# A transformer layer on eight cores: two-part rotary tables, the V projection moved ahead of Q/K, an affine moved from ScalarE to VectorE

## The diff under test

The rotary tables get a second, bfloat16 part that holds what float32 rounding lost, and each bank's rotary gets two more multiplies and two more adds with them. The new tables lie where the V weights lay, so the V projection goes ahead of the Q and K projections and the tables are loaded behind it. The affine 2x-1 of the weight conversion goes from ScalarE's activation to a VectorE tensor_scalar.

```diff
--- before.py
+++ after.py
@@ -155,10 +155,11 @@
     cos = np.cos(ang)
     sin = np.sin(ang)
     sgn = np.where(np.arange(128) % 2 == 0, -1.0, 1.0)[:, None]
-    c["Cq"] = (0.125 * cos).astype(np.float32)
-    c["Sq"] = (0.125 * sgn * sin).astype(np.float32)
-    c["Ck"] = cos.astype(np.float32)
-    c["Sk"] = (sgn * sin).astype(np.float32)
+    for nm, exact in (("Cq", 0.125 * cos), ("Sq", 0.125 * sgn * sin),
+                      ("Ck", cos), ("Sk", sgn * sin)):
+        hi = exact.astype(np.float32)
+        c[nm] = hi
+        c[nm + "l"] = (exact - hi.astype(np.float64)).astype(BFD)
     tq = np.arange(128)[:, None]
     cw = np.arange(384)[None, :]
     valid = (cw > tq + 6) & (cw <= tq + 256)
@@ -175,6 +176,8 @@
     ("ident_f32", (128, 128), F32), ("ident_bf", (128, 128), BF16),
     ("Cq", (128, 2048), F32), ("Sq", (128, 2048), F32),
     ("Ck", (128, 2048), F32), ("Sk", (128, 2048), F32),
+    ("Cql", (128, 2048), BF16), ("Sql", (128, 2048), BF16),
+    ("Ckl", (128, 2048), BF16), ("Skl", (128, 2048), BF16),
     ("maskT", (128, 384), F32), ("ones_bf", (128, 1), BF16),
     ("neg1", (128, 1), F32),
     ("onesc2", (1, 128), F32), ("one11", (1, 1), F32),
@@ -261,6 +264,8 @@
     sb_sqd = r4("sqdump", [128, 1024], F32, 12288)
     sb_wqb = [r4(f"wqkbf{i}", [128, 1024], BF16, 16384 + i * 2048) for i in range(2)]
     sb_wvb = r4("wv_bf", [128, 8192], BF16, 20480)
+    sb_lot = {nm: r4(nm + "l", [128, 2048], BF16, 20480 + i * 4096)
+              for i, nm in enumerate(("Cq", "Sq", "Ck", "Sk"))}
     sb_wvs = r4("wv_st", [128, 1024], F32, 36864)
     sb_swp = [r4("swp", [128, 512], F32, 40960),
               r4("swp1", [128, 512], F32, 36864)]
@@ -282,6 +287,7 @@
     B = _Buf
     b_const = B("const")
     b_cs = B("cs_tables")
+    b_cslo = B("cs_lo")
     b_sca = B("sca")
     b_sb2 = B("sb2")
     b_xb = [B(f"xb{i}") for i in range(2)]
@@ -341,9 +347,13 @@
 
     sb_konst = dict(ident_f32=sb_idf, ident_bf=sb_idb, Cq=sb_Cq, Sq=sb_Sq,
                     Ck=sb_Ck, Sk=sb_Sk, maskT=sb_mask, ones_bf=sb_1bf,
-                    neg1=sb_neg1, onesc2=sb_oc2, one11=sb_one11, onesc1=sb_oc1)
+                    neg1=sb_neg1, onesc2=sb_oc2, one11=sb_one11, onesc1=sb_oc1,
+                    Cql=sb_lot["Cq"], Sql=sb_lot["Sq"], Ckl=sb_lot["Ck"],
+                    Skl=sb_lot["Sk"])
 
     def ldconst(name):
+        if name.endswith("l") and name != "maskT":
+            return
         buf = b_cs if name[0] in "CS" and name != "maskT" else b_const
         dma("sync", sb_konst[name][:], dconst[name].ap(),
             pwrites=(buf,), tag=f"ld_{name}")
@@ -432,6 +442,27 @@
                    tag=f"tpev{t}_{g}")
     b_wqs[1].absorb([b_sqd])
 
+    for tt in range(NTT):
+        for og in range(2):
+            bank = psf[4 + ((tt * 2 + og) % 2)]
+            bb = b_psf[4 + ((tt * 2 + og) % 2)]
+            for kc in range(8):
+                mm(bank[:, 0:512],
+                   sb_xn[:, kc * 2048 + tt * 128: kc * 2048 + tt * 128 + 128],
+                   sb_wvb[:, kc * 1024 + og * 512: kc * 1024 + og * 512 + 512],
+                   kc == 0, kc == 7,
+                   reads=(b_xnf[kc][tt // 4], b_wvb),
+                   writes=(bb,) if kc == 0 else (), pwrites=(bb,) if kc else (),
+                   tag=f"v{tt}_{og}_{kc}")
+            dst = sb_vt[:, tt * 1024 + og * 512: tt * 1024 + og * 512 + 512]
+            sch.op("scalar", lambda e, d=dst, bank=bank: e.copy(d, bank[:, 0:512]),
+                   reads=(bb,), pwrites=(b_vt[tt],), tag=f"vev{tt}_{og}")
+
+    b_cslo.absorb([b_wvb])
+    for nm in ("Cq", "Sq", "Ck", "Sk"):
+        dma("sync", sb_lot[nm][:], dconst[nm + "l"].ap(), pwrites=(b_cslo,),
+            tag=f"ld_{nm}l")
+
     swmask = []
     for i in range(16):
         swmask += [2 * i + 1, 2 * i]
@@ -446,6 +477,8 @@
                    reads=(bstg,), writes=(bwb,), tag=f"cwqk{m}")
         isq = m < 8
         ctab, stab = (sb_Cq, sb_Sq) if isq else (sb_Ck, sb_Sk)
+        ctabl = sb_lot["Cq" if isq else "Ck"]
+        stabl = sb_lot["Sq" if isq else "Sk"]
         dstt = sb_q if isq else sb_k
         bdst = b_q[m] if isq else b_k[m - 8]
         chunk = m if isq else m - 8
@@ -465,32 +498,28 @@
             sch.op("vector", lambda e, bank=bank, swp=swp: e.stream_shuffle(
                 swp[:], bank[:, 0:512], swmask),
                    reads=(bb,), writes=(bswp,), tag=f"rp_sh{m}_{nt}")
+            sch.op("vector", lambda e, stabl=stabl, cs=cs, swp=swp, tr1=tr1:
+                   e.tensor_mul(tr1[:], swp[:], stabl[:, cs]),
+                   reads=(bswp, b_cslo), writes=(btr1,), tag=f"rp_sl{m}_{nt}")
+            sch.op("vector", lambda e, stab=stab, cs=cs, swp=swp: e.tensor_mul(
+                swp[:], swp[:], stab[:, cs]),
+                   reads=(bswp, b_cs), writes=(bswp,), tag=f"rp_s{m}_{nt}")
+            sch.op("vector", lambda e, swp=swp, tr1=tr1: e.tensor_add(
+                swp[:], swp[:], tr1[:]),
+                   reads=(bswp, btr1), writes=(bswp,), tag=f"rp_sa{m}_{nt}")
+            sch.op("vector", lambda e, bank=bank, ctabl=ctabl, cs=cs, tr1=tr1:
+                   e.tensor_mul(tr1[:], bank[:, 0:512], ctabl[:, cs]),
+                   reads=(bb, b_cslo), writes=(btr1,), tag=f"rp_cl{m}_{nt}")
+            sch.op("vector", lambda e, swp=swp, tr1=tr1: e.tensor_add(
+                swp[:], swp[:], tr1[:]),
+                   reads=(bswp, btr1), writes=(bswp,), tag=f"rp_ca{m}_{nt}")
             sch.op("vector", lambda e, bank=bank, ctab=ctab, cs=cs, tr1=tr1:
                    e.tensor_mul(tr1[:], bank[:, 0:512], ctab[:, cs]),
                    reads=(bb, b_cs), writes=(btr1,), tag=f"rp_c{m}_{nt}")
-            sch.op("vector", lambda e, stab=stab, cs=cs, swp=swp: e.tensor_mul(
-                swp[:], swp[:], stab[:, cs]),
-                   reads=(bswp, b_cs), writes=(bswp,), tag=f"rp_s{m}_{nt}")
             dst = dstt[:, chunk * 2048 + nt * 512: chunk * 2048 + nt * 512 + 512]
             sch.op("vector", lambda e, d=dst, tr1=tr1, swp=swp: e.tensor_add(
                 d, tr1[:], swp[:]),
                    reads=(btr1, bswp), pwrites=(bdst,), tag=f"rp_o{m}_{nt}")
-    for tt in range(NTT):
-        for og in range(2):
-            bank = psf[4 + ((tt * 2 + og) % 2)]
-            bb = b_psf[4 + ((tt * 2 + og) % 2)]
-            for kc in range(8):
-                mm(bank[:, 0:512],
-                   sb_xn[:, kc * 2048 + tt * 128: kc * 2048 + tt * 128 + 128],
-                   sb_wvb[:, kc * 1024 + og * 512: kc * 1024 + og * 512 + 512],
-                   kc == 0, kc == 7,
-                   reads=(b_xnf[kc][tt // 4], b_wvb),
-                   writes=(bb,) if kc == 0 else (), pwrites=(bb,) if kc else (),
-                   tag=f"v{tt}_{og}_{kc}")
-            dst = sb_vt[:, tt * 1024 + og * 512: tt * 1024 + og * 512 + 512]
-            sch.op("scalar", lambda e, d=dst, bank=bank: e.copy(d, bank[:, 0:512]),
-                   reads=(bb,), pwrites=(b_vt[tt],), tag=f"vev{tt}_{og}")
-
     if "xn_f" in ddbg:
         dma("sync", ddbg["xn_f"].ap(), sb_xn[:], reads=tuple(b for row in b_xnf for b in row), pwrites=(b_dbg,), tag="dbg_xn")
     if "q_f" in ddbg:
@@ -532,11 +561,10 @@
                    tag=f"cvs{tagn}")
 
         def s2aff():
-            sch.op("scalar", lambda e: e.activation(
-                sb_cvA[ia][:, 0:n], sb_cvA[ia][:, 0:n], AF.Identity,
-                scale=2.0, bias=sb_neg1[:, 0:1]),
-                   reads=(b_cvA[ia], b_const), writes=(b_cvA[ia],),
-                   tag=f"cvf{tagn}")
+            sch.op("vector", lambda e: e.tensor_scalar(
+                sb_cvA[ia][:, 0:n], sb_cvA[ia][:, 0:n], 2.0, -1.0,
+                op0=ALU.mult, op1=ALU.add),
+                   reads=(b_cvA[ia],), writes=(b_cvA[ia],), tag=f"cvf{tagn}")
 
         def s3():
             dma("sync", dst_ap, sb_cvA[ia][:, 0:n], reads=(b_cvA[ia],),
@@ -751,10 +779,10 @@
         b_slab[i2].absorb([b_cvA[0], b_cvA[1], b_cvC[0], b_cvC[1],
                            b_wqs[0], b_wqs[1], b_wqb[0], b_wqb[1]] + b_T1)
     for i2 in range(2):
-        b_gb[i2].absorb([b_T1[4], b_T1[5], b_wqb[0], b_wqb[1]])
-        b_pb[i2].absorb(b_T1 + b_Pe)
+        b_gb[i2].absorb([b_T1[4], b_T1[5], b_wqb[0], b_wqb[1], b_cslo])
+        b_pb[i2].absorb(b_T1 + b_Pe + [b_cslo])
     for i2 in range(4):
-        b_ob[i2].absorb(b_Pe + b_PeT + [b_wvs] + b_swp + b_tr1)
+        b_ob[i2].absorb(b_Pe + b_PeT + [b_wvs, b_cslo] + b_swp + b_tr1)
 
     def rounds(total, size):
         out = []
```

## What the kernel has to compute

```python
def _apply_rope(q, k):
    ...
    def rot(x):
        xr = x.reshape(B, H, T, D // 2, 2)
        xa, xb = (xr[..., 0], xr[..., 1])
        ya = xa * cos - xb * sin
        yb = xa * sin + xb * cos
        return jnp.stack([ya, yb], axis=-1).reshape(B, H, T, D)
    return (rot(q), rot(k))
...
xn = _layernorm(x, axis=-1)
# s: q,k,v = xn @ in_proj_w.T; rotary on q,k; 16 heads of 64;
#    softmax over a causal window of 250; then @ out_proj_w.T
s = _L0_attn_ref(xn, L0_attn_in_proj_w, L0_attn_out_proj_w)
# ffn: three layers, 2048 (xn, -xn) -> 4096 -> 4096 -> 1024,
#      weights where(bool, 1, -1)
g = _silu(_L0_ffn_ref(xn, k0, k1, k2, s0, s1, s2))
x = x + s * g
```

## Where the time went without the edit

| | us |
|---|---|
| median of 3 runs (range) | 2627.72 (2625.67 to 2629.32) |
| profiled execution, span of its slowest core | 2627.8 |
| busy: TensorE, VectorE, ScalarE | 1960.2, 763.2, 571.5 |
| 180 to 240 us: VectorE busy, TensorE busy | 56.90, 45.73 of 60 |
| 540 to 600 us: VectorE, ScalarE, TensorE busy | 19.83, 40.55, 21.05 of 60 |
| granted clock at 180 to 240, at 540 to 600 us | 1.00, 0.50 |

### Profiler output for the unedited kernel

The page is one execution under the profiler, slowest core; times in us unless marked ns, Lnnn a source line. Parts: engine busy times, 40 slices in busy tenths (PEclk is TensorE's granted clock), DMA queues, the critical chain, the costliest instruction groups (busy, mean ns, idle before and its releaser), DMA issues.

```text
span 2627.8 us, 39530 instructions; the slowest of 8 cores (2590.7 to 2627.8 us)
## 1 busy us (share of the span) xinstructions
PE 1960.2 (75%) x9254; PEld 888.1 (34%) x9254; DVE 763.2 (29%) x1649; ACT 571.5 (22%) x1314; POOL 67.9 (3%) x132
## 2 busy tenths in 40 slices
PE   0257792333333579989998889998799998799996
PEld 0232241111111234434443334443344443344443
DVE  0359934333333478431100220011120011210011
ACT  1330022576666899100000000000000000000000
POOL 0000001100001100000000000000000000000000
PEclk9999995555555555999999889998899999899998
DMA  4221107655555420145555355545355553455552
GB/s 145 75 97 49 57 25 240 212 195 187 185 192 180 149 90 2 49 139 157 148 155 167 86 160 157 151 143 157 116 157 150 156 181 116 133 153 152 151 175 84
DMA packets 326336, 359.37 MB, mean 137 GB/s; under 512 B 9946, under 2 KB 284636, under 8 KB 325596
## 3 DMA queue, kind: packets, MB, share of 16 engines
q1 hardware_dynamic: 307676, 298.12, 37.0%
q0 software_dynamic: 18432, 58.73, 6.9%
HBM read 268.73 MB, written 58.72 MB: 125 GB/s over the span
## 4 chain that ended last, share of the span: by engine, by line
PE 63%; DMA 21%; DVE 5%; ACT 5%; issue 4%; SPq 0%; ACTq 0%; DVEq 0%; POOL 0%; POOLq 0%
PE psf L334 59%; DMA cvA<-k 7%; DMA w1s<-cvA 4%; ACT cvA L535 3%; PE psf L339 2%; DMA slab<-w0s 2%; PE psb L339 2%; DVE swp L465 2%; DMA cvC<-k0b 2%; DVE tr L469 1%; DMA w0s<-cvA 1%; DMA wv_st<-wv 1%; DMA out<-outb 1%; DVE pbuf L894 1%; DMA w2s<-cvA 1%
## 5 line engine op out<-in xcount | busy, mean ns | idle before, releaser
L334 PE MATMUL psf<-t,slab 128*128 128x512 bf16 x5120 | 1113.1, 380 | 3.2 <-DMA slab<-w2s 2.1
L334 PEld LDWEIGHTS psf<-t,slab 128*128 128x128 bf16 x5120 | 502.1, 98 | 611.5 <-issue 11.0
L334 PE MATMUL psf<-k_f,q_f 64*128 64x384 bf16 (+2 forms) x256 | 119.2, 467 | 277.4 <-ACT a_t L669 277.4
L844 DVE TENSOR_SCALAR t<-psf,s012b 128x512 bf16<-128x512 f32 x128 | 88.4, 745 | 797.3 <-PE psf L334 797.3
L334 PE MATMUL psf<-xn_f,slab 128*128 128x512 bf16 x1024 | 252.4, 412 | 50.9 <-DMA slab<-w0s 50.9
L889 ACT ACTIVATE gbuf<-psf,s012b 128x512 f32<-128x512 f32 x32 | 20.7, 684 | 1149.1 <-PE psf L334 1146.2
L535 ACT ACTIVATE cvA<-cvA,neg 128x2048 bf16<-128x2048 bf16 (+1 forms) x96 | 164.5, 1714 | 142.8 <-DMA cvA<-k 142.8
L339 PE MATMUL psb<-ident_bf,Pe 128*128 128x128 bf16 x720 | 117.3, 296 | 79.1 <-ACT Pe L619 76.9
L334 PEld LDWEIGHTS psf<-xn_f,slab 128*128 128x128 bf16 x1024 | 107.4, 105 | 193.2 <-issue 91.9
L619 ACT ACTIVATE Pe<-T,mneg 128x384 bf16<-128x384 f32 (+2 forms) x256 | 157.8, 616 | 57.3 <-DVE rec L640 56.5
L334 PE MATMUL psf<-xn_f,wqkbf 128*128 128x512 bf16 x512 | 120.6, 380 | 42.8 <-DVE tr L469 42.8
(11 more groups left out here) (51 smaller groups left out, 860.4 us busy)
## 6 DMA issues: line engine op xcount, KB each, us to landing
slab<-w1s SPq DMA_DIRECT2D x160, 768.0 KB, 4.9
cvA<-k POOLq DMA_DIRECT2D x64, 512.0 KB, 4.2
w1s<-cvA SPq DMA_DIRECT2D x64, 512.0 KB, 4.1
slab<-w0s SPq DMA_DIRECT2D x40, 768.0 KB, 4.9
slab<-w2s SPq DMA_DIRECT2D x32, 768.0 KB, 5.8
xbuf<-x SPq DMA_DIRECT2D x16, 512.0 KB, 3.2
wqkst<-wqk SPq DMA_DIRECT2D x16, 512.0 KB, 3.3
cvA<-k0a POOLq DMA_DIRECT2D x16, 512.0 KB, 4.5
```

Source lines behind the costliest of these rows:

```text
L334: e.matmul(o, l, r, start=st, stop=sp),
L844: sch.op("vector", lambda e, d=dst, bk=bk: e.tensor_scalar(d, psf[bk][:, 0:512], sb_sb2[:, 1:2], 0.0, op0=ALU.mult, op1=ALU.max), reads=(b ...
```

## On the chip

The kernel now needs 7.8% more time.

| | before | after |
|---|---|---|
| median, us (range) | 2630.0 (2625.67 to 2644.03, 10 runs) | 2833.53 (2828.77 to 2853.24, 9 runs) |
| ratio, 95% interval | | 1.0778 [1.0751, 1.0805]: slower |
| profiled execution, span of its slowest core | 2627.8 | 2843.5 |
| busy, slowest core: TensorE, VectorE, ScalarE | 1960.2, 763.2, 571.5 | 2040.1, 996.4, 421.2 |

The account below looks back on a forecast made before the run. VectorE was taken to bound the rotary stretch, a conversion buffer's round trip the attention stretch. 2627.7 + 174 + 11 + 9 - 50 = 2772 us, lowered to 2767 us, range 2735 to 2793 us.

Parts of the forecast that it names:

- the price of those operations: Rotary stretch: two more multiplies and two more adds per group, 4 x 680 ns x 64 = 174 us, all on the path.
- TensorE stays hidden: Rotary stretch: the projection matmuls stay under 5.5 us per group even if TensorE's granted clock halves.
- Table loads: Before the first rotary group, which waits for all four bfloat16 tables: about 10 us less a little overlap, +9 us.
- V ahead: Ahead of the rotary stretch, V's matmuls no longer hide VectorE's last four banks: +11 us.
- The affine on VectorE: Attention stretch: 40 us off 32 conversion round trips, about 1.25 us each, some 10 off half-sized conversions: -50 us.
- The strongest way to the other side: Attention stretch all at 1.2 us per unit, not 2.2: up to 200 us back, about 2620 us; faster 0.02.

## Review

### Why it got slower, and where the prediction failed

**Main cause.** The kernel works on Q and K in 64 banks (groups of 128 features by 512 tokens). The two multiplies and two adds that the change puts into each of the 64 banks of the rotary embedding cost about 228 us of VectorE time, in a stretch where VectorE alone sets the pace: from the first shuffle to the first subtract of the weight conversion, which follows it, it was 411.7 us instead of 170.5, of which 12.8 are a wait for the new tables. A bank went from 2.6 to 6.2 us. With those four operations left out, the other four in their old order and all else as changed, the kernel took 2593.6 us instead of 2833.5.

**The step that failed: the price of those operations.** The prediction took the mean duration of a multiply, 680 ns, times four, times 64: 174 us. Its direction was right; this term was 54 us too small, and that is most of the 60 us by which the sum of 2772 us was off. Two things are in it that pull opposite ways:

- Independent operations overlap. Before, they started 0.59 to 0.62 us apart with durations of 0.68 to 0.73. At 0.60 us, four more per bank are only 154 us.
- Dependent neighbours don't overlap. In the new order each of the seven operations behind the shuffle waits for the one directly ahead and starts 0.79 us after it or later (0.83 behind the shuffle itself); before, only one of the four did. Six more such waits of 0.19 us, times 64, are 73 us. 154 + 73 = 227.

That the second part lies in the order was shown: with the same eight operations issued for two banks in turn, nearly all starts were 0.60 us apart again and the rotary stretch fell by 79 us. Of a pair's 14 waits 13 were gone: 13 x 0.19 x 32 = 79 by the same figures. The trace before had both signs: four durations that add up to 2.78 us in a bank that took 2.61, and an idle time of 0.10 us (3.3 us over 32) that stood only before the last add of each bank. The Trainium skill, "VectorE: DVE Perf Modes", section "The DRAIN you can't avoid", says of eight copies, with a semaphore after each or after the last alone, that "the semaphore costs nothing extra here". For the shuffles, multiplies and adds of this kernel the runs differ: a wait on the direct predecessor costs 0.19 us from start to start.

**TensorE stays hidden: right.** The prediction held that TensorE's matmuls of a bank fit under VectorE's operations even at half clock. The granted clock was 1.00 in the rotary stretch before and about 0.6 after, a mix of both levels (1.2 and 2.4 GHz). The windows of the kernel after, V and then the rotary stretch (stretch and length, busy us of TensorE, its weight loads, VectorE, ScalarE and GpSimd with counts, granted clock, DMA share, GB/s):

```profile
180.00:240.00 60.00, 58.94 (x274) 26.52 (x271) 0.74 (x2) 18.20 (x31) 0.00 (x0) 1.00 0.05 19
300.00:360.00 60.00, 31.18 (x76) 9.49 (x77) 52.78 (x88) 2.63 (x3) 0.00 (x0) 0.64 0.08 27
```

TensorE was full at V, then busy for half of the time, and the clock fell. A bank's eight matmuls took 3.0 to 3.6 us there, against 6.2 us for VectorE's operations.

**Table loads: nearly right.** Foreseen +9 us for loading the four new tables before the first bank; VectorE waited 12.8 us. The four loads of 3 to 5 us ran one after another.

**V ahead: right in kind, too small.** Foreseen +11 us, on the ground that V behind the rotary stretch hid only VectorE's last four banks. With V moved and nothing else, attention ended 23 us later. The 57 us of the V projection in front delay everything by 55 us. The conversion of the first layer's weights, which runs beside attention and had V beside it before, then gives 40 of them back, and that of the second layer loses 7 again.

**The affine on VectorE: right in kind, too small.** Foreseen -50 us. The instruction fell from 2.00 to 0.69 us, as judged. Alone it made the kernel before about 74 us faster. With V ahead it was worth about 60 us: 2652.8 us with ScalarE's affine and the old rotary against 2593.6 us with VectorE's (that second kernel also loads the new tables, which nothing waits for). The Trainium skill gives 693 ns for a bfloat16 `tensor_scalar` of 2048 elements in SBUF ("VectorE: DVE Perf Modes", section "The perf-mode tier table (the rule you actually need)"). The 690 ns here agree.

The prediction gave the full-sized conversions of the second layer 40 us and the half-sized ones of the third 10. Alone, the affine on VectorE saved 61 and 11: the second layer's round trips (load, affine, store of one buffer) became 1.9 us shorter, not 1.3. Why, and why the saving is larger with V behind, isn't settled. With VectorE's affine a conversion of the second layer took 4.6 us with V behind and 4.9 with V ahead (293.8 and 311.3 us over 64). In the chain of waits of the kernel with the affine alone moved, loads of 4.0 to 4.6 us and stores of 2.6 to 3.7 us follow each other like this (start us, duration us, what):

```profile
619.60 3.98 DMA cvA<-k
...
624.45 2.63 DMA w1s<-cvA
...
627.66 4.62 DMA cvA<-k
...
633.15 3.68 DMA w1s<-cvA
```

The two buffers may collide less there, or ScalarE's queue may have held more than the affine. The traces show signs of both: with the affine alone moved, it started 0.16 us behind the landing of its load instead of 0.36, and from issue to landing a load took 4.2 us instead of 4.4 (second layer, means over the eight cores, worked out from the starts and landings). No run tells them apart.

**The strongest way to the other side** was that attention would run, once ScalarE was free, at the pace that it has after the last conversion. It didn't: from the first subtract to the first copy into `a_f` it took 605 us instead of 697, and 46 of those 92 us are V that stood in it before (57.4 less 11). On the slowest core a unit (one head of one token tile) took 3.0 us while conversions ran, against 3.2 before, and 1.19 us behind them in both kernels. DMA round trips stay on the chain, as the prediction said. Its price for this way was misread, though: a unit took 2.55 us on the average of all 256 before, not 2.2, and at 1.2 us the 175 units with conversions would have returned about 350 us, not 200.

**The sum by what was measured:** V ahead +23, tables +13, rotary +228, affine about -60: +204 us. Attention ended 204.2 us later, and the medians differ by 203.5.

### What to carry to other kernels

Where one engine sets the pace with many short operations, price an added one by the distance between starts in the timeline, not by its mean duration, and ask of each whether it reads or overwrites what its direct predecessor touches. When several tiles pass through the same chain of operations, issue them in turn; with two tiles that took 79 us out of 412 here, and the attention stretch behind it took 7 us more. When a change bundles a costly part with a useful one, run the parts alone: the affine on VectorE was worth about 74 us and was buried under the rotary's loss.

### What the runs showed of the hardware

- VectorE starts an independent operation of 512 float32 elements 0.60 us after the one ahead, while each shows 0.68 us; one that waits for the operation directly ahead starts 0.79 us after it. One unrelated operation in between is enough to hide that wait. A shuffle directly behind another shuffle started 0.76 us after it, though independent.
- The affine 2x-1 in bfloat16 over 128 x 2048 elements takes 0.69 us on VectorE and 2.00 us on ScalarE.
